# Moving the pair sums, softmax differences and weight split of a product-key FFN from VectorE to GpSimd, with columns turned ahead of the projection

## The edit

- Pair sums (`pair_up`) and the softmax differences go from VectorE to GpSimd. Each waits there for a counter of one-hot groups besides its input: the sums for the first group of step n, the differences for all four.
- The weights are split into three bf16 parts by GpSimd ahead of the transposition instead of by VectorE behind it; the two index columns and the three parts are then transposed in bf16, five transpositions for three in float32.
- `turn_cols` moves on TensorE from the middle of the last unit of a step to the head of the next step, ahead of `project`, and ScalarE copies its result out of PSUM. One-hot group 0 moves with it to behind the search for the best keys.
- ScalarE casts the key numbers to bf16 instead of VectorE.
- Ranks and column halves are decoded with bf16 rounding of offset floats, in place of integer shifts and masks.
- VectorE's order is new, with the last two masks in halves between the dependent steps of the decoding, and `INNER`, which spreads `inner` over the units, leaves six of sixteen pieces to the last unit instead of three.

```diff
-INNER = (0, 2, 5, 8, 10, 13, 16)
+INNER = (0, 2, 4, 6, 8, 10, 16)
+RANK0 = 1032
+EVEN0 = 258
...
-        topi = sb("f_topi", [TP, SEG, 2, TK], U32)
+        topi = sb("f_topi", [TP, TK, 2, 2, HEADS], U32)
...
             def turn_cols(fr, behind):
                 upto(pe, s_taken, behind, 4)
                 upto(pe, cols_done, fr, 1)
+                upto(pe, split_step, fr, 5)
+                wk = WK[:].bitcast(BF16)
+                for k in range(2):
+                    mm = nc.tensor.transpose(wk[:, k * TP:k * TP + TP], cols[:, k, :], identb[:])
                 for k in range(3):
-                    mm = nc.tensor.transpose(WK[:, k * TP:k * TP + TP], cols[:, k, :], ident[:])
+                    mm = nc.tensor.transpose(wk[:, (2 + k) * TP:(3 + k) * TP], wparts[:, k, :], identb[:])
                 mm.then_inc(idx_ready.sem, 1)
...
             inner(0, 0, range(NP // 2))
-            turn_cols(0, 1)
             for n, pair, par, has1, has2, behind in steps(pe):
+                turn_cols(n, n + 1 if has1 else n)
                 for u in range(UNITS):
                     if behind and u < 2:
...
-                        turn_cols(n + 1, n + 2 if has2 else n + 1)
...
+            def copy_cols(fr, par):
+                upto(act, idx_ready, fr, 1)
+                wk = WK[:].bitcast(BF16)
+                nc.scalar.copy(idx[:, par], wk[:, 0:2 * TP].rearrange("p (n t) -> p n t", n=2)).then_inc(idx_taken.sem, 1)
+                nc.scalar.copy(part[:, par].rearrange("p a k l -> p k a l"),
+                               wk[:, 2 * TP:5 * TP].rearrange("p (k a l) -> p k a l", k=3, l=TL)).then_inc(idx_taken.sem, 1)
+            def key_numbers(fr):
+                upto(act, numbered, fr, 1)
+                nc.scalar.copy(topf[:], topi[:]).then_inc(topf_done.sem, 1)
             def exps(fr):
                 upto(act, diff_done, fr, 1)
...
             for n, pair, par, has1, has2, behind in steps(act):
+                copy_cols(n, par)
                 if has2:
                     act.wait_ge(hx_loaded[par], pair * 16 + 32)
                     normalise(n + 2, par)
...
-                    upto(act, cols_done, n, 1)
-                    act.sem_inc(spare, 1)
...
+                        if u == 2:
+                            key_numbers(n + 1)
+                        if u == UNITS - 1:
+                            exps(n + 1)
                         relu(n + 1, 1 - par, range(INNER[u - 2], INNER[u - 1]))
-                        if u == 5:
-                            exps(n + 1)
...
+            def key_numbers(fr, par):
+                upto(dve, best_found, fr, 1)
+                dve.sem_inc(spare, 1)
+                for c, hd, side in segs:
+                    last = V.max_index(topi[:, :, side, c, hd], top[:, c * HEADS + hd, side, :], sc[:, par, c, hd, side, :])
+                last.then_inc(numbered.sem, 1)
             def best_pairs(fr):
...
+                upto(dve, paired, fr, 1)
+                dve.sem_inc(spare, 1)
                 for s in range(SEG):
                     last = V.max(best[:, s, :], pairs[:, s].rearrange("p a b -> p (a b)"))
+                last.then_inc(pairs_found.sem, 1)
+            def pair_numbers(fr):
+                upto(dve, pairs_found, fr, 1)
+                dve.sem_inc(spare, 1)
+                for s in range(SEG):
+                    last = V.max_index(besti[:, s // HEADS, :, s % HEADS], best[:, s, :], pairs[:, s].rearrange("p a b -> p (a b)"))
                 mark(last)
...
+            def first_ranks(fr):
                 met(fr)
...
+                mark(V.tensor_scalar(rankf[:, 0], besti[:], RANK0 - 3.5, None, ALU.add))
+            def second_ranks(fr):
                 met(fr)
...
+                flat = lambda x: x.rearrange("p c k h -> p (c k h)")
+                mark(V.scalar_tensor_tensor(flat(rankf[:, 1]), flat(besti[:]), float(RANK0), flat(rankf[:, 0]),
+                                            ALU.add, ALU.subtract))
+            def compare_ranks(fr):
                 met(fr)
                 mark(V.tensor_tensor(same[:],
                                      rankf[:].rearrange("p d c k h -> p (d c k h)").rearrange("p (o r) -> p o r", o=1
                                                                                              ).to_broadcast([TP, TK, 2 * R]),
                                      places8[:], ALU.is_equal))
+            def numbers_at_ranks(fr):
+                upto(dve, topf_done, fr, 1)
                 met(fr)
                 mark(V.tensor_tensor(pick[:].rearrange("p a (e k h) -> p (a e) k h", k=TK, h=HEADS),
                                      same[:].rearrange("p a (e k h) -> p (a e) k h", k=TK, h=HEADS),
...
             def add_up(fr):
                 met(fr)
                 mark(V.tensor_tensor(half[:, 0:4], pick[:, 0:4], pick[:, 4:8], ALU.add))
+                upto(dve, exp_done, fr, 1)
+                V.tensor_reduce(esum[:, 0, :], ex[:, 1], axis=AX.X, op=ALU.add).then_inc(dve_step.sem, 1)
+                n_step[0] += 1
+                upto(dve, dve_step, fr, n_step[0] - 1)
+                mark(V.tensor_tensor(half[:, 4:6], half[:, 0:2], half[:, 2:4], ALU.add))
+                upto(dve, dve_step, fr, n_step[0] - 1)
+                V.reciprocal(esum[:, 1, :], esum[:, 0, :]).then_inc(dve_step.sem, 1)
+                n_step[0] += 1
+                upto(dve, dve_step, fr, n_step[0] - 1)
+                mark(V.tensor_tensor(got[:].rearrange("p d r -> p (d r)"), half[:, 4], half[:, 5], ALU.add))
+            def places(fr):
+                upto(dve, dve_step, fr, n_step[0] - 1)
+                V.tensor_tensor(wcol[:].rearrange("p (c k h) -> p c h k", c=2, k=TK),
+                                ex[:, 1].rearrange("p (c h) k -> p c h k", c=2),
+                                esum[:, 1, :].rearrange("p (c h o) -> p c h o", c=2, o=1).to_broadcast([TP, 2, HEADS, TK]),
+                                ALU.mult).then_inc(weights_done.sem, 1)
                 met(fr)
...
+                then(V.tensor_scalar(even[:], got[:, 1], EVEN0 - 0.5, None, ALU.add), fr)
+                mark(V.scalar_tensor_tensor(odd[:], got[:, 1], float(EVEN0), even[:], ALU.add, ALU.subtract))
+                V.tensor_scalar(cols[:, 1, :], even[:], -float(EVEN0), 0.5, ALU.add, ALU.mult)
                 met(fr)
...
+                V.scalar_tensor_tensor(cols[:, 0, :], odd[:], float(FK), got[:, 0],
                                        ALU.mult, ALU.add).then_inc(cols_done.sem, 1)
...
-            def weigh(n, par, u):
+            def weigh(n, par, u, some=(0, 1)):
                 slot, t0 = u % 2, u * UNIT
                 if u == 0:
                     upto(dve, inner_taken, n, NP // 2)
                 upto(dve, aa_ready[slot], n, u // 2 + 1)
-                for c in range(2):
+                for c in some:
                     sl = act_in[:, par, :, c * TP + t0:c * TP + t0 + UNIT]
                     last = V.tensor_tensor(sl, sl, AA[slot][c][:].rearrange("p (t n) -> p n t", n=NP), ALU.mult)
-                last.then_inc(aa_taken[slot].sem, 1)
+                if c == 1:
+                    last.then_inc(aa_taken[slot].sem, 1)
...
+            best_pairs(0)
+            pair_numbers(0)
+            first_ranks(0)
+            second_ranks(0)
+            compare_ranks(0)
             numbers_at_ranks(0)
             add_up(0)
             places(0)
...
             assert n_step[0] == dve_step.per, n_step
             for n, pair, par, has1, has2, behind in steps(dve):
                 fr, other = n + 1, 1 - par
                 if has2:
                     dve.wait_ge(hx_loaded[par], pair * 16 + 32)
                     statistics(n + 2, par)
...
                 if has1:
                     best_keys(fr, other)
...
+                hot_group(n, par, 0)
                 if has1:
...
+                    key_numbers(fr, other)
+                hot_group(n, par, 1)
                 if behind:
                     dve.wait_ge(hr_loaded[other], pair * 16 + 16 * par)
                     add_back(n - 1, other)
...
+                weigh(n, par, 0)
+                weigh(n, par, 1)
+                hot_group(n, par, 2)
                 weigh(n, par, 2)
+                weigh(n, par, 3)
                 if has1:
                     best_pairs(fr)
...
                 hot_group(n, par, 3)
+                weigh(n, par, 4)
+                weigh(n, par, 5)
                 if has1:
                     pair_numbers(fr)
...
+                weigh(n, par, 6, (0,))
                 if has1:
...
+                    first_ranks(fr)
+                weigh(n, par, 6, (1,))
+                if has1:
+                    second_ranks(fr)
+                weigh(n, par, 7, (0,))
+                if has1:
+                    compare_ranks(fr)
+                weigh(n, par, 7, (1,))
                 if has1:
                     numbers_at_ranks(fr)
...
                     add_up(fr)
                     places(fr)
...
```

(138 more changed lines are left out.)

## The computation

```python
h = L0_tok(x)                          # patches, 4 transformer layers
h = concat([cls_tok, h], axis=1)
h = h + L0_attn(layernorm(h))
h = h + L0_ffn(layernorm(h))

def L0_ffn(x, Wq, bq, keys, w_down, w_up):      # 8 heads, 64 keys per half, top 8
    q1, q2 = halves of (x @ Wq + bq).reshape(-1, 8, 128)
    s1 = einsum('bhc,hnc->bhn', q1, keys[:, 0]); s2 = einsum('bhc,hnc->bhn', q2, keys[:, 1])
    s1t, i1 = top_k(s1, 8); s2t, i2 = top_k(s2, 8)
    all_scores = (s1t[..., :, None] + s2t[..., None, :])     # 64 pair sums per head
    all_idx = (i1[..., :, None] * 64 + i2[..., None, :])
    scores, best = top_k(all_scores, 8)
    indices = take_along_axis(all_idx, best)
    inner = einsum('bd,bhkd->bhk', x, w_down[indices])
    vals = relu(inner) * softmax(scores)
    return einsum('bhk,bhkd->bd', vals, w_up[indices])
```

## The kernel as it stood

| what | value |
| --- | --- |
| median of 3 runs | 8434.81 us (8429.16 to 8444.83) |
| profiled execution: its time, its span | 8431.05 us, 8426.6 us |
| granted TensorE clock over the span | 0.879 |
| VectorE busy over the span | 6795.1 us (81%) |
| TensorE matmul busy over the span | 6782.0 us (80%) |
| ScalarE, GpSimd busy over the span | 3191.5 us, 1868.7 us |
| VectorE share of the chain that ended last | 22% (TensorE 5%, issue 6%) |

### Profiler output for the unedited kernel

How to read it: one execution, slowest core, us unless ns; L and a number is a source line. 1 busy time by engine, 2 the same in 40 slices (tenths; PEclk the granted TensorE clock), 3 DMA queues, 4 the chain that set the end, 5 groups by cost and what they waited for, 6 DMA issues and landing times. The chain is left out here.

```text
span 8426.6 us, 214041 instructions
## 1 busy us (share of the span) xinstructions
PE 6782.0 (80%) x81626; PEld 5204.1 (62%) x81626; DVE 6795.1 (81%) x24876; ACT 3191.5 (38%) x6847; POOL 1868.7 (22%) x2305
## 2 busy tenths in 40 slices
PE   8788888888888888835777777768888888888888
PEld 8566666666666666624555555547677677766776
DVE  2666666666666666668999999969999999999998
ACT  0444444444444444424555555522222222222221
POOL 0222222222222222223444444410000000000000
PEclk9899888888888888867888888879999999999998
DMA  6333333333333333300000000010000000000000
GB/s 195 53 47 47 47 50 48 48 48 52 48 46 45 48 47 44 48 13 5 5 4 4 5 4 4 5 33 9 10 10 8 10 10 10 8 10 10 10 8 8
DMA packets 335682, 245.80 MB, mean 29 GB/s; under 512 B 36150, under 2 KB 333401, under 8 KB 334332
## 3 DMA queue, kind: packets, MB, share of 16 engines
q1 hardware_dynamic: 334716, 232.82, 16.4%
HBM read 61.50 MB, written 13.04 MB: 9 GB/s over the span
## 5 line engine op out<-in xcount | busy, mean ns | idle before, releaser
L585 DVE TENSOR_REDUCE negmax<-S 99x4 f32<-99x788 f32 x1024 | 1001.3, 978 | 1038.0 <-PE S L352 1025.4
L471 ACT ACTIVATE probs<-ST 99x792 f32<-99x792 f32 x1024 | 851.2, 831 | 1652.3 <-PE ST L362 1651.2
L1388 PE MATMUL f_IN<-f_zT,f_wd 128*128 128x256 f32 x3200 | 880.5, 429 | 0.0
L1388 PEld LDWEIGHTS f_IN<-f_zT,f_wd 128*128 128x128 f32 x3200 | 644.4, 213 | 173.7 <-issue 50.1
L1411 PE MATMUL f_OT<-f_wu,f_act 128*128 128x128 f32 x6400 | 739.3, 277 | 1.4 <-issue 1.4
L1411 PEld LDWEIGHTS f_OT<-f_wu,f_act 128*128 128x128 f32 x6400 | 730.4, 193 | 8.3 <-issue 2.1
L1400 PE MATMUL f_AA<-f_hotp,f_hot 64*128 64x32 bf16 x38400 | 546.1, 174 | 233.1 <-DVE f_act L1656 198.2
L362 PE MATMUL ST<-qs,ks 99*99 99x198 bf16 x4096 | 580.5, 269 | 176.7 <-ACT probs L471 158.4
L352 PE MATMUL S<-ks,qs 96*99 96x198 bf16 x4096 | 578.8, 267 | 177.6 <-DVE negmax L585 150.5
L1462 ACT ACTIVATE f_act<-f_IN 128x512 f32<-128x512 f32 x800 | 478.1, 598 | 637.1 <-PE f_IN L1388 637.1
L1400 PEld LDWEIGHTS f_AA<-f_hotp,f_hot 64*128 64x128 bf16 x38400 | 511.6, 94 | 335.7 <-issue 311.6
(11 more groups left out here) (183 smaller groups left out, 13561.3 us busy)
## 6 DMA issues: line engine op xcount, KB each, us to landing
qs<-parts SPq DMA_DIRECT2D x768, 99.0 KB, 3.6
ks<-parts SPq DMA_DIRECT2D x768, 99.0 KB, 4.5
xbuf<-x_in SPq DMA_DIRECT2D x64, 588.0 KB, 4.4
f_hx<-tokens SPq DMA_DIRECT2D x50, 128.0 KB, 2.2
f_hr<-tokens SPq DMA_DIRECT2D x50, 128.0 KB, 2.1
out<-f_hr SPq DMA_DIRECT2D x50, 128.0 KB, 1.8
qs<-mrows SPq DMA_DIRECT2D x256, 9.3 KB
tokens<-h SPq DMA_DIRECT2D x64, 49.5 KB
```

Of the source, the lines that this page charges most:

```text
L471: A.activation(probs[:, p].rearrange("p h k w -> p h (k w)"), ST[:, :, 0:2 * W], ACT.Exp, scale=float(HD) ** -0.5).then_inc(st_taken, 1)
L585: V.tensor_reduce(negmax[:, j, :, 2 * p:2 * p + 2].rearrange("p q h -> p h q"), S[:, :, 0:2 * W].rearrange("p h (q k) -> p h q k", q=2)[:, ...
L1388: mm = nc.tensor.matmul(IN[k % 2][:, m * STEP:m * STEP + STEP], wd[:, 2 * k + m, :], zT[:, par, :], start=True, stop=True)
```

## Expected

VectorE was taken to bound the FFN: a 56 us step, less 4.2 and 0.8, plus a 1.5 us wait, was put at 52.7. Saving 3.3 over 49 steps, 160 us, gave 8,275 us, 8 times in 10 between 8,190 and 8,350.

## On the chip

The kernel now needs 1.8% less time.

| what | before | after |
| --- | --- | --- |
| median | 8439.31 us (4 runs: the three above and one more) | 8286.55 us (8275.34 to 8303.52, 4 runs) |
| ratio of the runs | | 0.9822, 95% interval 0.9801 to 0.9843 |
| profiled execution: its time, its span | 8431.05 us, 8426.6 us | 8275.34 us, 8272.4 us |
| mean FFN step (first to last `add_back`, 49 steps) | 55.90 us | 53.22 us |

The change takes 153 us off. The spans of the profiled executions differ by 154 us, and `add_back`, which adds the finished output of a step to its tokens, shows where. First, the summaries of its line in the kernel before and after (count, min/median/max ns, first and last start).

A forecast was written before the change was run, and what follows sets the result against it.

The forecast's parts named there:

- VectorE sets the pace at 54 of 56 us: In the FFN, VectorE was taken to work about 54 us of each 56 us step, TensorE about 49.
- 5 us leave its sequence, 4.2 of them moved work and 0.8 from the new decoding: VectorE's FFN step: sums, cast, differences, splitting and copying passes count 4.2 us, decoding 0.8 more, leaving about 51 us.
- the 0.74 of before: Cast of the key numbers on VectorE in the FFN, counted at 0.74 us among the work taken away.
- VectorE then waits 1.5 us for TensorE's last unit: In each FFN step, the shortened VectorE sequence would wait about 1.5 us for TensorE's last unit.
- The forecast of 3.3 us a step: The FFN step was to fall by 3.3 us to about 52.7 us.
- a forecast of 160: Total gain expected in the FFN: 3.3 us less a step over 49 steps, 160 us.
- GpSimd held up by VectorE: FFN, strongest slower case: five GpSimd passes delayed, columns about 8 us late, step 2.5 us longer, 8,557 us; slower 0.09.

## Looking back

### Why the prediction was right, and where it was off

The prediction said 8,275 us; 8286.55 was measured. The main cause of the gain is that four kinds of work left VectorE's sequence, which set the step: the weight split, the pair sums, the softmax differences and the cast of the key numbers. With all four put back on VectorE, and the new order and decoding kept, the kernel took 8416.35 us, 130 of the 153 us more, and a step 55.68 us in place of 53.22; with the weight split alone put back it took 8363.64, so the split carries 77 us and the pair sums, cast and differences 53. No run moved this work in the old order, so what it would have gained there is open.

- "VectorE sets the pace at 54 of 56 us": right. Its busy time went from 53.7 to 49.3 us a step, and putting work back cost time.
- "5 us leave its sequence, 4.2 of them moved work and 0.8 from the new decoding": the sum was about right, its terms were not. Apart from its waits for TensorE's weights and those put down to issue, VectorE's step fell from 55.8 to 50.1 us, by 5.7. With the four kinds of work put back it was 53.1 us. So the moved work is 3.0 us of it, and 2.7 came from the order, the decoding and the copy of the index columns by ScalarE. The cast is an example: put back, it took 0.28 us in the new layout of the key numbers, not the 0.74 of before. But those 2.7 us do not show by themselves: with the work back on VectorE the step was only 0.22 us below the 55.90 of before, since the new order had brought a wait for TensorE's weights of 2.3 us a step (82.4 us over 35 waits in 2,000 us).
- "VectorE then waits 1.5 us for TensorE's last unit": the mechanism was right, the size was not. The wait was 2.4 us a step. With four pieces of the inner product shifted into the last unit it fell by 1.6 us, the step by 1.63 us and the time by 85 us, to 8201.71: so this wait does lie on the path.
- Not foreseen: 0.7 us a step in which VectorE stands at the statistics, once in four steps for 3.0 us. The forecast of 3.3 us a step was itself not quite the sum of its terms, 56 less 5.0 plus 1.5, which is 52.5 us and not 52.7. The larger wait and this one took 1.6 us, and the 0.7 us more that left VectorE's sequence offset part of it. So the steps came out 2.67 us shorter: 131 us over 49 steps instead of 160.
- Not counted: the FFN's start, before the first step ends, is 16 us shorter, which gave back half of that miss. With the four kinds of work back on VectorE it was still 13 us shorter, so most of it comes from the new order and decoding. That the time came so near, 153 us less against a forecast of 160, is therefore partly luck: errors of both signs met.
- "GpSimd held up by VectorE" as the way to a slower end: it did not happen, since where GpSimd's passes now run they show no such delay (the split took 2.25 us in all). VectorE pays a little for it: two passes at the end of its decoding took 0.38 and 0.39 us, and 0.29 each with the split on VectorE. But the collision itself is real: without the waits that hold GpSimd's pair sums and differences back until one-hot passes of VectorE are through, the kernel took 8396.11 us, 110 more. There the one that started later stood still, and it was VectorE: 3.38 us for a one-hot pass of 1.76, begun 0.55 us into the pair sums. The Trainium skill, "SBUF — State Buffer", section "Who interferes with whom", says that a VectorE instruction with two SBUF inputs contends with a GpSimd instruction that reads SBUF, that such contention is an exclusive lock, and that the order of issue decides who blocks. The trace agrees, with 1.62 us of the pass left when the sums end.
- TensorE's granted clock rose from 0.93 to 0.96. It was 0.96 too in the longer steps without GpSimd's waits (54.84 us) and with the split put back (54.57), and 0.94 in the shorter ones with the inner product shifted (51.59): it is not what set the step. What part of the gain it helped was not measured.

### What to carry to other kernels

When one engine sets the step, price each piece taken from it at its elapsed time, then lay the slower parts of the next engine's order along the shortened sequence: here 5.7 us a step left VectorE's sequence and 3.0 came back as waits, 1.6 of which a shift of work behind the awaited unit gave back. Work for GpSimd should be started at a chosen point beside VectorE instructions that it doesn't collide with: starting the pair sums early, with 20 us to spare before their result was wanted, cost 110 us, because the engine on the critical path paid: a step grew by 1.62 us, as much as one of its passes was held up.

### What the hardware showed that was not expected

In the collisions between GpSimd and VectorE here the pass that started later got longer. With the waits taken out that hold GpSimd's passes back, the pair sums started 0.17 us after a one-hot comparison of VectorE. They grew from 1.95 to 2.31 us, and the comparison kept its 0.68. The one-hot pass that started 0.55 us into the sums grew from 1.76 to 3.38. The softmax differences, begun 0.16 us after another such comparison, took 0.77 us instead of 0.40:

```profile
7070.18 0.68 DVE L1646 TENSOR_TENSOR f_hotc<-f_idx,f_iota 128x1024 bf16<-128x1024 bf16 x1
```

```profile
7070.34 0.77 POOL L1780 TENSOR_TENSOR f_ex<-f_best 128x128 f32<-128x128 f32 x1 [26.45 <-DVE f_best L1572]
```

In the changed kernel VectorE's 3 us at the statistics come once in the four steps that the loop's body holds, 12 times in the run:

```profile
L1546 DVE BATCH_NORM_STATS2 f_stats<-f_hx x100: 269/278/295, 5542.3 to 8112.3; 128x6 f32<-128x128 f32 x100
its engine sat idle before it (us, times) until:
  issue: 35.5, 12
```

Before the change the instructions ahead of that place were one-hot passes of up to 2.28 us, and no such wait was there; after it they are ten of 0.2 to 0.7 us. With the five passes of the weight split put back on VectorE there it fell to 0.7 us, and 0.4 at the search behind it. This fits a jump back to the loop's start whose cost more work ahead of it covers. No run here changed the loop, so that is argued and not shown. The Trainium skill, "Runtime: NRT & Kernel Launch", section "Instruction fetch mechanics", says that a taken branch whose target lies outside the instructions held at that moment waits until they have been fetched. That this is what happens here, no run shows.
